# Attention on TensorE: the next batch's maxima chunk ahead of the attention chunk, both of the same number

## The edit

`LAG` goes from 1 to 0, and the block with the maxima's products moves ahead of the attention's products and of the wait for the maxima's rows. In iteration c TensorE used to issue attention chunk c and then maxima chunk c - 1; it now issues maxima chunk c and then attention chunk c. The other engines' code is unchanged.

```diff
-    LAG = 1
+    LAG = 0
...
                 for c in range(NC + 2):
+                    if maxima_ and 0 <= c - LAG < NC:
+                        if (c - LAG) % (NC // 2) == 0:
+                            wait(pe, stacked[1 - u][(c - LAG) * 2 // NC], of_parity(i + 1, 1 - u, STACK_DMAS))
+                        maxima_chunk(i, 1 - u, c - LAG)
                     if attend and c % (NC // 2) == 0 and c < NC:
                         wait(pe, max_moved[u][c * 2 // NC], of_parity(i, u, PARTS))
                     if attend and c < NC:
                         attend_chunk(i, u, c)
-                    if maxima_ and 0 <= c - LAG < NC:
-                        if (c - LAG) % (NC // 2) == 0:
-                            wait(pe, stacked[1 - u][(c - LAG) * 2 // NC], of_parity(i + 1, 1 - u, STACK_DMAS))
-                        maxima_chunk(i, 1 - u, c - LAG)
```

## The program it belongs to

```python
kv = _ln(x, kvn_w, kvn_b) @ kv_w + kv_b
q = (_ln(x, qn_w, qn_b) @ q_w + q_b).reshape(b, c, HEAD, HD).transpose(0, 2, 1, 3)
q = _rotary(q, x, rh_w, rh_b)
k = _rotary(k, x, rh_w, rh_b)
qn = _ln(q, ln_w, ln_b)
kn = _ln(k, ln_w, ln_b)
scores = jnp.einsum('bhqd,bhkd->bhqk', qn, kn) / np.sqrt(HD).astype(np.float32)
attn = jax.nn.softmax(scores, axis=-1)
a = jnp.einsum('bhqk,bhkd->bhqd', attn, v)
a = a.transpose(0, 2, 1, 3).reshape(b, c, dims)
return a @ out_w + out_b
```

## Baseline

| what | value |
|---|---|
| median of three runs | 3154.28 us |
| profiled execution: its own time | 3153.83 us |
| profiled execution: span | 3152.0 us |
| TensorE matmul busy, whole span | 2160.3 us (69%) |
| VectorE busy | 1970.0 us (63%) |
| ScalarE busy | 1112.5 us (35%) |
| reductions of the maxima L1164, x512 | 345.6 us busy, 686 ns each |
| exponentials L957, x512 | 288.5 us busy, 584 ns each |
| one batch, from the transposes L888 at 900.60 us to the next at 922.93 us | 22.3 us |

### Its profile

How to read it: one execution, slowest core, us unless ns; L and a number is a source line. 1 busy time by engine, 2 the same in 40 slices (tenths; PEclk the granted TensorE clock), 3 DMA queues, 4 the chain that set the end, 5 groups by cost and what they waited for, 6 DMA issues and landing times. The chain is left out here.

```text
span 3152.0 us, 55215 instructions
## 1 busy us (share of the span) xinstructions
PE 2160.3 (69%) x14052; PEld 1479.2 (47%) x14053; DVE 1970.0 (63%) x5649; ACT 1112.5 (35%) x2153; POOL 1522.7 (48%) x1687
## 2 busy tenths in 40 slices
PE   3184588888888637744999992058885379999900
PEld 1173244444444315543888882023333358888700
DVE  7764588888888486586232654368888933336632
ACT  3121366666666432221444441011111134444400
POOL 0010333333333100137777777746662677777674
PEclk9597699999999868955999996579997589999955
DMA  2900232232323100022565652100002145656523
GB/s 66 320 0 4 62 76 70 72 72 70 75 67 78 33 1 1 1 106 82 165 171 165 170 164 78 50 4 0 0 0 84 41 130 166 170 158 171 148 53 85
DMA packets 336803, 269.88 MB, mean 86 GB/s; under 512 B 42380, under 2 KB 310354, under 8 KB 336210
## 3 DMA queue, kind: packets, MB, share of 16 engines
q1 hardware_dynamic: 202578, 151.46, 17.1%
q0 software_dynamic: 32768, 67.17, 7.1%
q10 hardware_dynamic: 101376, 50.34, 6.6%
HBM read 141.22 MB, written 125.83 MB: 85 GB/s over the span
## 5 line engine op out<-in xcount | busy, mean ns | idle before, releaser
L1164 DVE TENSOR_REDUCE att_maxima<-all_psum 128x2 f32<-128x512 f32 x512 | 345.6, 686 | 134.9 <-PE all_psum L828 120.4
L1344 POOL DMA_INDIRECT slots_x<-moe_b_x_scaled,moe_b_pos x256 | 255.2, 997 | 139.4 <-issue 77.7
L1344 POOL DMA_INDIRECT slots_x<-moe_a_x_scaled,moe_a_pos x256 | 255.3, 997 | 127.2 <-issue 77.8
L957 ACT ACTIVATE att_exps<-all_psum 128x512 f32<-128x512 f32 x512 | 288.5, 584 | 42.2 <-PE all_psum L817 41.4
L1355 POOL DMA_INDIRECT moe_b_gathered<-slots_y,moe_b_pos x256 | 247.4, 966 | 86.8 <-issue 78.9
L1355 POOL DMA_INDIRECT moe_a_gathered<-slots_y,moe_a_pos x256 | 247.9, 969 | 83.9 <-issue 80.6
L817 PE MATMUL all_psum<-att_q_stack,att_k_stack 128*128 128x256 bf16 x1024 | 194.6, 278 | 69.9 <-ACT att_exps L957 36.6
L828 PE MATMUL all_psum<-att_k_stack,att_q_stack 128*128 128x256 bf16 x1024 | 200.7, 279 | 31.0 <-DMA att_q_stack<-zeros 10.7
L1681 DVE TENSOR_SCALAR moe_a_lin<-all_psum 128x512 f32<-128x512 f32 x96 | 66.4, 691 | 248.1 <-ACT moe_a_act_glu L1519 247.7
L1681 DVE TENSOR_SCALAR moe_b_lin<-all_psum 128x512 f32<-128x512 f32 x96 | 66.4, 691 | 247.0 <-ACT moe_b_act_glu L1519 246.6
L1429 PE MATMUL all_psum<-moe_a_w,moe_a_slot_x_T 128*128 x768 | 185.2, 385 | 0.0
(11 more groups left out here) (498 smaller groups left out, 5303.3 us busy)
## 6 DMA issues: line engine op xcount, KB each, us to landing
slots_x<-zeros SPq DMA_DIRECT2D x48, 512.0 KB, 6.9
moe_a_slot_x<-slots_x SPq DMA_DIRECT2D x96, 256.0 KB
slots_y<-moe_a_slot_y ACTq DMA_DIRECT2D x96, 256.0 KB
moe_b_slot_x<-slots_x SPq DMA_DIRECT2D x96, 256.0 KB
slots_y<-moe_b_slot_y ACTq DMA_DIRECT2D x96, 256.0 KB
att_k_stack<-att_parts SPq DMA_DIRECT2D x192, 96.0 KB
att_parts<-att_qk_parts SPq DMA_DIRECT2D x64, 192.0 KB, 2.2
att_q_stack<-att_parts SPq DMA_DIRECT2D x128, 64.0 KB
```

The lines of the kernel that those rows point to most:

```text
L957: act.activation(probs[:, c % RING, :], bank[B_ATT[c % 2]], ACT.Exp, scale=float(1.0 / np.sqrt(DH))).then_inc(exp_ready, 1)
L1164: dve.tensor_reduce(maxima[:, qt, CH * pair:CH * (pair + 1)], bank[B_MAX[c % 2]].rearrange("p (h k) -> p h k", h=CH), AXX, ALU.max).then_i ...
L1344: pool.indirect_dma_start(out=slots_x, out_offset=bass.IndirectOffsetOnAxis(ap=pos[:, t, k:k + 1], axis=0), in_=xs_all[:, t, :], in_offset ...
```

## Expected

The prediction took TensorE's in-order queue plus waits as the bound: 1.8 us gross per batch, less 0.3 taken back, net 1.5 us times 32 batches is 48 us. It forecast 3106 us, between 3065 and 3150.

## Timing with the edit

The kernel needs nearly the same time, 0.47% less.

The kernel after takes 3138.82 us (median of 5, 3134.66 to 3144.52), against 3154.28 us before: ratio 0.9953, 95% interval 0.9937 to 0.9968. It is 15.5 us faster, a third of the 48 us forecast, and inside the range from 3065 to 3150 us. The profiled execution is the slowest of the five: 3144.52 us, span 3142.7 us.

The account below looks back on a forecast made before the run.

Parts of the forecast that it names:

- TensorE's in-order queue plus its waits: Stage where the change acts: TensorE takes 22.3 us per batch, busy 18.78; five listed waits make 3.1 us per batch.
- The waits that should go: TensorE's waits per batch: 0.4 us off for scaled heads, 0.8 first exponentials, 0.2 attended, 0.4 maxima's rows; gross 1.8.
- The term for the maxima's rows: TensorE's wait at the turn: its chain begins earlier and first maxima's products go ahead of it, so 0.4 us off.
- The 1.0 us that the prediction started from: TensorE's wait for the maxima's rows at the turn, per batch: 5.9 us over six batches.
- The reason given for them: VectorE's work behind its reduction c comes about one chunk, some 1.2 us, earlier against TensorE's own order.
- I take back 0.3: Per batch: VectorE gets denser and the wait for its reductions also holds back the attention's products, costing 0.3 us.
- the 1.5 us forecast: Net gain per batch: 1.8 us gross less 0.3 taken back, which times 32 batches is 48 us.
- The case that the prediction made for a slowdown: TensorE meets reductions ahead of attention's products, ScalarE starves, that wait grows six or seven times: 3180 us; slower 0.12.

## Review

### Why the prediction was right in direction and wrong in size

The main cause: the change does take away most of the waits it was credited with, but TensorE then meets VectorE's block of output work (the output's addition and its statistics) at the turn of the batch. The wait for the maxima's reductions grew from 0.2 to 2.3 us per batch. It came as idle time of 1.5 to 1.7 us in one piece, and in 11 of 22 batches TensorE's clock fell to half in it or just behind it. With the statistics moved away from the turn, to where VectorE idles, the very same change is worth 51.5 us, 3128.79 to 3077.31 us; with them there, 15.5 us, 3154.28 to 3138.82 us.

Point by point:

- What bounds the stage: the prediction took TensorE's in-order queue plus its waits. That held as a description. It missed that VectorE's block would set the length of a batch as soon as the other waits went: each half of the change alone (the maxima chunk one iteration earlier; the maxima's products ahead of the attention's) and both together gave nearly the same batch, 21.3 to 22.1 us at the full clock, and with both together and the statistics moved it was 19.9 and 20.2 us.
- The waits that should go: it took off 0.4 us per batch for the scaled heads, 0.8 for the first exponentials, 0.2 for attended and 0.4 for the maxima's rows, 1.8 us gross. Over 20 batches the scaled heads gave back 0.5 us, the exponentials 1.7 (1.3 at the attention's products and 0.4 at the maxima's), attended 0.5 in two places: 54.9 / 20 = 2.7 us where 1.4 were granted. The term for the maxima's rows missed: that wait went from 13.0 / 20 = 0.65 to 11.5 / 20 = 0.6 us. The 1.0 us that the prediction started from was an average of six batches with one wait of 1.9 us in it.
- The reason given for them, that VectorE's work comes one chunk earlier against TensorE's order, was right for the heads: with the chunk earlier and the old order, that wait was gone; with the new order alone it stayed at 0.4 us. It was not the only reason for the exponentials: the order alone removed that wait as well.
- The step that failed is "I take back 0.3" for denser VectorE work and its reductions standing ahead of the attention's products. The trace shows 2.3 - 0.2 = 2.1 us per batch. The waits as a whole fell by 0.5 us, and a batch at the full clock by 22.55 - 21.7 = 0.85 us, instead of 1.5. That the kernel still got faster is in part luck: 2.1 us taken back from the 1.8 us granted would have made it slower, and only the waits that the prediction had sized too small outweighed it.
- The kernel before already showed the block: there too the statistics ran up to reduction 0, but TensorE was late enough for other reasons that it stood only 0.47 us for the reduction. VectorE and TensorE of the kernel before, at the turn:

```profile
909.54 0.28 DVE L1115 TENSOR_SCALAR x_stats<-att_bn_new 128x4 f32 x1
910.03 1.29 DVE L1164 TENSOR_REDUCE att_maxima<-all_psum 128x2 f32<-128x512 f32 x2 [0.21 <-PE all_psum L828]
```

```profile
910.78 0.39 PE L828 MATMUL all_psum<-att_k_stack,att_q_stack 128*128 128x256 bf16 x2 [0.47 <-DVE att_maxima L1164]
```

- With the statistics moved in both kernels, the change made a batch 21.65 - 20.05 = 1.6 us shorter, close to the 1.5 us forecast.
- The clock was not in the sum at all. From 470 to 970 us the lost clock time, the sum of (1 - granted clock) over windows of 1 us, rose from 5.1 to 20.6 us. Batches with a dip took 22.85 and 23.55 us against 21.4 and 22.0, about 1.5 us each. With twelve useless matmuls in the wait the clock stayed at full from 470 to 970 us and the kernel took 3123.57 us: the dips cost 15.3 us in the median run.
- Together, from the measured times: moving the statistics is worth 25.5 us in the kernel before (3154.28 to 3128.79) and 46.3 us in the kernel after with its clock kept up (3123.57 to 3077.31). The difference, some 21 us, is what the block withheld from the change; 15 us went by the clock, and 15.5 us of the 51.5 are left. The kernel before had a few dips too, so the split is good to a few microseconds.
- One half alone was better than the whole: with only the maxima chunk one iteration earlier and the old order, the kernel took 3125.22 us and lost no clock from 470 to 970 us; with the order alone it took 3134.96 us and lost 10.2 us.
- The case that the prediction made for a slowdown had the right mechanism. The maxima's products wait ahead of the attention's, and ScalarE idles behind them: its idle time ahead of the exponentials grew from 42.2 us, as the line of the kernel before has it, to 107.8 us. The wait for the reductions grew even more than that case said, from 4.7 to 46.1 us in 20 batches, nearly ten times where it had six or seven. The outcome was the other one because the waits that went were larger than it granted.

```profile
L957 ACT ACTIVATE att_exps<-all_psum 128x512 f32<-128x512 f32 x512 | 288.5, 584 | 42.2 <-PE all_psum L817 41.4
```

- The runs of the kernel after spread over 9.9 us, those with the matmuls in the wait over 4.7 us. A number of dips that differs from run to run would fit that, but only one run of each kernel has a trace, and the kernel after with its statistics moved spread over 14.9 us with 1.2 us of clock lost from 470 to 970 us. So the reason for the spread is not shown.

The Trainium skill, "TensorE: Matmul & The Clock Gate", Terms, puts the penalty at the throttled time times the missing share of the clock. The trace agrees for the two batches with a dip from 899.30 to 922.15 and 922.15 to 945.70 us: 7% missing of 22.85 and 23.55 us makes an estimate of 1.6 us each, against 1.45 and 1.55 us that these batches are longer.

### What to carry to other kernels

When a reordering removes waits of an in-order engine, look for what its partner does in that time: a block of unrelated work between two links of the handshake can set the next bound, and moving the block can be worth far more than the reordering (here 61.5 us of 3138.82). Measure the halves of a change by themselves: here one of them alone was 13.6 us faster than both (3125.22 against 3138.82 us). Judge a schedule by where its idle time stands as well as by its sum: with about 3 us of waiting per batch in both, two idles of 1.1 to 1.3 us kept TensorE's full clock from 470 to 970 us, and one of 0.5 to 0.8 with one of 1.5 to 1.7 us lost it in half of the batches. Where a wait can't be removed, matmuls whose result nobody reads can keep the clock up (here 15.3 us).

### What the runs showed of the hardware

- TensorE's clock fell from full to half around single idles of 1.5 to 1.7 us, in a stage in which TensorE was busy for 387.81 of 450 us. In the dip shown above it fell inside the idle that ended at 901.92 us: the windows show 1.00 from 900 to 901 us, 0.80 in the next microsecond, 0.50 in the three after, and 1.00 again from 905 us. Other dips began only after matmuls had started again, up to 0.5 us behind the idle (idle to 675.84 us; clock 1.00 in the window from 675 and 0.66 in the one from 676 us).
- 11 of 22 batches lost clock this way. Idles of 1.7 and 1.5 us alternate from batch to batch; a dip followed 7 of the 10 of 1.7 us and 3 of the 11 of 1.5 us (the eleventh dip, at 474 us, followed idles of 1.49 and 0.65 us). What decides which was not settled.
- The length of the longest idle is not the whole rule either. Both halves of the change had idles of up to 1.3 us in every second batch, and the one with the new order still lost 10.2 us of clock (a third idle of 0.4 us follows there), the other none. The kernel before lost 5.1 us in three dips, at 524, 661 and 797 us, behind idles of only 0.7, 0.9 to 1.0 and 0.9 us in a row. This stays open.
- Twelve matmuls of 256 columns each into an idle bank, in a wait of 1.5 to 1.7 us, cost no measurable time (batches of 21.4 and 22.0 us, as without them at the full clock) and kept the clock at full from 470 to 970 us.
